# Reordering the second attention's decay arguments and moving a bf16 split from GpSimd to VectorE

## The edit

In the loop, TensorE issues the arguments of the next pair ahead of the products of the pair before, and the mask and row matmuls of `arg` alternate by bank. ScalarE takes the next exponential before the numerator, and the copies of late transposes move behind the square and the next block's normalisation. The split of the second half into bf16 parts goes from GpSimd, iterations 12 and 13, to VectorE, in iteration 12 right behind the scan; the first half's split stays on VectorE.

```diff
--- before.py
+++ after.py
@@ -1308,18 +1308,6 @@
         g = self.EARLY + (i - 2) // 2
         return g if i % 2 == 0 and self.EARLY <= g < 16 else None
 
-    def three_parts(self, w, hf, kind):
-
-        s, e, rest = self.s, w.e, self.gates[:, hf, 0] if kind else self.t1[:, hf]
-        n = 10 * hf + 5 * kind
-        w.wait_ge(s["scan"], 8 * hf + 7)
-        for i in range(3):
-            w.wait_ge(s["parts"], n + 2 * i)
-            e.tensor_copy(self.parts[:, hf, kind, i, :], rest).then_inc(s["parts"], 1)
-            if i < 2:
-                w.wait_ge(s["parts"], n + 2 * i + 1)
-                e.tensor_tensor(rest, rest, self.parts[:, hf, kind, i, :], ALU.subtract).then_inc(s["parts"], 1)
-
     def kt_landed(self, w, p):
         w.wait_ge(self.s_ctx[p % 3], 16 * (p // 3 + 1))
 
@@ -1454,7 +1442,6 @@
                 w.wait_ge(s["qt_sb"], 2 * self.EARLY)
             for b in range(2):
                 e.matmul(psum[:, 2 + b, :], self.ident16[:, :], self.mask16[:, :, :].rearrange("p n t -> p (n t)"), start=True, stop=False)
-            for b in range(2):
                 r = e.matmul(psum[:, 2 + b, :], self.a_row[0:35, p % 2, :], self.m_row[0:35, p % 2, b].rearrange("r n t -> r (n t)"),
                              start=False, stop=True)
             r.then_inc(s["arg"], 1)
@@ -1502,6 +1489,8 @@
             made = self.late_group(i - 2)
             if made is not None:
                 gates(made)
+            if i + 1 < self.NP:
+                arg(i + 1)
             if 0 <= i - 1:
                 weighted(i - 1)
             if made is not None:
@@ -1511,8 +1500,6 @@
                     turn(self.late_group(i - n), n)
             if i == 14:
                 columns(1)
-            if i + 1 < self.NP:
-                arg(i + 1)
             if i == 24:
                 self.fw.pe_rows(w, 7)
             if i == 26:
@@ -1597,14 +1584,10 @@
         for i in range(self.NP + 13):
             if self.late_group(i - 2) is not None:
                 gates(self.late_group(i - 2))
-            if 0 <= i - 1 < self.NP:
-                numerator(i - 1)
-            for n in range(2):
-                if self.late_group(i - n) is not None:
-                    turned(self.late_group(i - n), n)
             if i + 1 < self.NP:
                 decay_exp(i + 1)
             if 0 <= i - 1 < self.NP:
+                numerator(i - 1)
                 square(i - 1)
             if 0 <= i - 11 < self.NP:
                 next_normed(i - 11)
@@ -1620,6 +1603,9 @@
                 self.fw.act_normalise(w, 3, self.minus)
             if i == self.NP + 11:
                 self.fw.act_cast(w, 1)
+            for n in range(2):
+                if self.late_group(i - n) is not None:
+                    turned(self.late_group(i - n), n)
             if i == 11:
                 log_forget(1)
             if i == 14:
@@ -1663,6 +1649,18 @@
             w.wait_ge(s["scan"], 8 * hf + 6)
             e.tensor_scalar(self.t1[:, hf], gf, -1.0, None, ALU.mult).then_inc(s["scan"], 1)
 
+        def three_parts(hf):
+
+            w.wait_ge(s["scan"], 8 * hf + 7)
+            for kind, rest in ((0, self.t1[:, hf]), (1, self.gates[:, hf, 0])):
+                n = 10 * hf + 5 * kind
+                for i in range(3):
+                    w.wait_ge(s["parts"], n + 2 * i)
+                    e.tensor_copy(self.parts[:, hf, kind, i, :], rest).then_inc(s["parts"], 1)
+                    if i < 2:
+                        w.wait_ge(s["parts"], n + 2 * i + 1)
+                        e.tensor_tensor(rest, rest, self.parts[:, hf, kind, i, :], ALU.subtract).then_inc(s["parts"], 1)
+
         def maximum(hf):
             e.tensor_tensor(self.t2[:, hf], self.cs[:, hf], self.gates[:, hf, 1], ALU.add).then_inc(s["scan"], 1)
 
@@ -1727,8 +1725,7 @@
                 log_forget(0)
             if b == 41:
                 scan(0)
-                self.three_parts(w, 0, 0)
-                self.three_parts(w, 0, 1)
+                three_parts(0)
                 maximum(0)
         for i in range(self.NP + 13):
             if i < self.NP:
@@ -1760,6 +1757,7 @@
                 log_forget(1)
             if i == 12:
                 scan(1)
+                three_parts(1)
                 maximum(1)
             if i in (22, 23):
                 self.fw.dve_max(w, i - 22)
@@ -1807,8 +1805,6 @@
                 factor((i - 3) // 2)
             if 0 <= i - 4 < self.LAST:
                 scaled(i - 4)
-            if i in (12, 13):
-                self.three_parts(w, 1, i - 12)
             for q, (first, size) in enumerate(sh.GROUPS[3]):
                 if first + size == 2 * (i - 6) + 2:
                     next_moments(q)
```

## The computation

```python
log_fg = jax.nn.log_sigmoid(fg)
cs = jnp.cumsum(log_fg, axis=2)
log_fg_mat = jnp.where(ltr, cs - jnp.swapaxes(cs, 2, 3), -jnp.inf)
log_D = log_fg_mat + jnp.swapaxes(ig, 2, 3)
max_log_D = jnp.max(log_D, axis=-1, keepdims=True)
D = jnp.exp(log_D - max_log_D)
qk = jnp.einsum('bhsd,bhtd->bhst', qh, kh) / jnp.sqrt(jnp.float32(DH))
C = qk * D
normalizer = jnp.maximum(jnp.abs(jnp.sum(C, axis=-1, keepdims=True)), jnp.exp(-max_log_D))
h = jnp.einsum('bhst,bhtd->bhsd', C / (normalizer + EPS), vh)
...
x = x + jnp.tanh(g_xattn[1]) * layernorm_per_head(h) * outnorm_scale
```

## Baseline

| | |
|---|---|
| measured time, median of 3 runs | 1381.65 us (1380.04 to 1381.99) |
| profiled execution | 1381.65 us, its span 1379.8 us |
| TensorE busy over the span | 1260.7 us (91%) |
| VectorE busy | 1149.2 us (83%) |
| ScalarE busy | 1033.1 us (75%) |
| GpSimd busy | 771.2 us (56%) |
| mean of one, from 1000 to 1150 us: exponential L1561, ScalarE | 1024 ns |
| numerator L1568 and L1570, ScalarE | 175 and 592 ns |
| copy of a late transpose L1538, ScalarE | 598 ns |
| product with the decay L1678, VectorE | 1219 ns |
| power L1791, GpSimd | 3223 ns |

### Profiler output for the unedited kernel

One profiled execution on the slowest core, in us unless ns is written; L12 is line 12 of the kernel. 1 busy time (PEld: TensorE's weight loads), 2 busy tenths in 40 slices (PEclk: granted clock), 3 DMA queues, 4 the chain that ended last, 5 costly groups with the idle time before them and its releaser, 6 DMA issues.

```text
span 1379.8 us, 31029 instructions
## 1 busy us (share of the span) xinstructions
PE 1260.7 (91%) x11617; PEld 898.5 (65%) x11672; DVE 1149.2 (83%) x1878; ACT 1033.1 (75%) x1739; POOL 771.2 (56%) x1235
## 2 busy tenths in 40 slices
PE   4699999999999999999978999999889898488898
PEld 2467777776777777777645666666768677244376
DVE  3488888888888888888878999988558899979888
ACT  2288788787788777887747888888555656699897
POOL 2157686867768687776774443322305876878000
PEclk8699999999999999999969999999999978699999
DMA  9576767767676776766300000000455374048099
GB/s 152 110 148 121 136 131 150 136 118 151 122 140 133 136 143 120 125 123 113 89 27 1 1 1 2 1 1 1 136 155 150 82 183 110 12 206 343 14 404 375
DMA packets 124965, 165.73 MB, mean 120 GB/s; under 512 B 47362, under 2 KB 78210, under 8 KB 120450
## 3 DMA queue, kind: packets, MB, share of 16 engines
q1 hardware_dynamic: 124048, 162.95, 49.6%
q10 hardware_dynamic: 768, 0.79, 0.5%
HBM read 76.07 MB, written 35.65 MB: 81 GB/s over the span
## 4 chain that ended last, share of the span: by engine, by line
PE 57%; DVE 13%; ACT 11%; DMA 5%; issue 5%; SPq 4%; POOL 3%; ACTq 0%; DVEq 0%; POOLq 0%
PE psum L580 9%; PE psum L591 8%; PE psum L567 4%; PE psum L625 4%; PE psum L999 4%; DMA ctx_t<-in_ctx_t 4%; PE psum L555 4%; PE psum L1030 3%; ACT f_gelu L2092 3%; PE psum L1022 3%; PE psum L608 3%; SPq L396 3%; ACT f_gelu L2084 3%; PE psum L529 2%; PE psum L1481 2%
## 5 line engine op out<-in xcount | busy, mean ns | idle before, releaser
L779 DVE TENSOR_REDUCE neg_max<-psum 128x8 f32<-128x1024 f32 x256 | 312.9, 1222 | 77.7 <-PE psum L567 77.5
L708 ACT ACTIVATE exp_t<-psum 128x512 f32<-128x512 f32 x512 | 279.1, 601 | 116.1 <-PE psum L580 114.1
L886 POOL TENSOR_TENSOR rs<-rs,minus_half 128x16 f32<-128x16 f32 x64 | 186.3, 2911 | 5.0
L580 PE MATMUL psum<-q_stack,k_stack 50*128 50x128 f32 x2048 | 171.4, 286 | 2.6 <-ACT exp_t L708 2.5
L580 PEld LDWEIGHTS psum<-q_stack,k_stack 50*128 50x128 f32 x2048 | 136.9, 189 | 56.3 <-issue 38.8
L591 PE MATMUL psum<-exp_t,v_pad 128*32 128x256 f32 x2048 | 139.6, 391 | 0.0
L567 PE MATMUL psum<-k_stack,q_stack 48*128 48x256 f32 x1024 | 120.4, 311 | 15.2 <-DVE neg_max L779 11.3
L999 PE MATMUL psum<-f_w,f_xqt 128*128 128x512 bf16 x482 | 117.5, 385 | 9.5 <-DVE f_hid L1135 7.7
L90 DVE BATCH_NORM_STATS2 norm_stats<-x_state 128x6 f32<-128x256 f32 x256 | 98.4, 413 | 11.2 <-DMA x_state<-in_x 11.1
L697 ACT ACTIVATE q_stack<-psum 128x512 fp32r<-128x512 f32 x128 | 76.2, 595 | 28.4 <-PE psum L555 28.4
L1135 DVE SCALAR_TENSOR_TENSOR f_hid<-psum,f_sup,f_act 128x1024 f32<-128x1024 f32 x64 | 81.9, 1279 | 17.3 <-ACT f_act L1071 14.5
(11 more groups left out here) (236 smaller groups left out, 3059.3 us busy)
## 6 DMA issues: line engine op xcount, KB each, us to landing
k_stack<-k_hi SPq DMA_DIRECT2D x252, 128.0 KB, 4.4
g_scratch<-f_gelu SPq DMA_DIRECT2D x18, 1024.0 KB, 4.3
k_stack<-k_lo SPq DMA_DIRECT2D x126, 128.0 KB, 4.5
f_gelu<-g_scratch SPq DMA_DIRECT2D x12, 1024.0 KB, 11.7
ctx_t<-in_ctx_t SPq DMA_DIRECT2D x32, 256.0 KB, 5.2
x_state<-in_x SPq DMA_DIRECT2D x16, 512.0 KB, 6.3
v_in<-in_ctx SPq DMA_DIRECT2D x32, 256.0 KB, 4.2
v_scratch<-v_in SPq DMA_DIRECT2D x32, 256.0 KB, 4.4
```

What stands on the lines that cost most here:

```text
L580: r = e.matmul(psum[:, 2 + j, o:o + P], self.k_st[rows, b // 2 % self.NK, pair // 2 % 2, pair % 2, i, pair // 4, b % 2, :], self.q_st[rows ...
L708: e.activation(self.prob[:, n % 3, j].rearrange("p n w t -> p (n w t)"), psum[:, 2 + j, :], ACT.Exp).then_inc(s["exp"], 1)
L779: e.tensor_reduce(self.negm[:, b % 2, :, :, 2 * u:2 * u + 2].rearrange("p j w n -> p j n w"), psum[:, 0:2, :].rearrange("p j (n w k) -> p ...
L886: e.tensor_tensor(self.rs[:, i], self.rs[:, i], self.expo[:, :], ALU.pow).then_inc(s["pool"], 1)
```

## Timing with the edit

Change in run time: +0.56%.

The change made the kernel slower: 1389.4 us median of 6 runs (1385.3 to 1391.53) against 1380.85 us (1379.15 to 1383.15), a ratio of 1.0056 with a 95% interval of 1.0036 to 1.0076. The profiled execution after took 1385.16 us with a span of 1383.3 us, so it lies at the fast end of its runs. The profiled execution before, 1381.65 us, lies in the middle of its own; its mean granted clock of 0.956 is the lowest of the eight profiles of this study (0.962 to 0.974 in the others).

The account below looks back on a forecast made before the run. In the second attention's paired loop TensorE was taken to set the pace up to about 1072 us, VectorE afterwards. Terms -1 -1 +1.5 -3, about -3.5 us, gave 1378 us, 8 in 10 between 1371 and 1385.

Parts of the forecast that it names:

- The interleaved mask and argument matmuls are the same four.: TensorE's list in the second attention's paired loop: alternating masks and row products leaves the same four matmuls; no cost counted.
- The arguments before the products let the exponential start earlier; that costs TensorE nothing.: Paired loop: exponential starts some 2 us earlier, free for TensorE, shortening VectorE's waits; worth perhaps 1 us.
- The late copies: ScalarE, where TensorE is full: copies after the square stall TensorE 0.8 us four times; 1.5 us counted after VectorE's payback.
- The split: VectorE behind the scan, 1090 to 1110 us: 3.7 idle us mostly go against 2.8 us new work; gain about 1 us.
- The clock: 1130 to 1150 us, clock 0.69, two iterations about 7 us instead of 5: 3 us come back if removed stall helps.
- The strongest contrary case: Clock falls as before or longer, late copies stall TensorE in full, VectorE's 2.8 us are all added: 1385 us.

## Review

### Why the prediction was wrong

The forecast was 1378 us, slightly faster, with a range of 1371 to 1385; the kernel took 1389.4.

**The main cause.** In the loop's first eleven pairs of sequences TensorE sets the pace, and the new order of its list makes the same matmuls take longer. Measured from one start of VectorE's product of scores and decay to the next, with pairs counted from 0, pairs 0 to 11 took 50.39 us before and 57.80 after, +7.4 us. Single edits account for it. Moving the next pair's argument (the mask and row matmuls, with its exponential on ScalarE) ahead of the product with the values, alone, on the kernel before: +3.4 us. Alternating masks and row products, alone, on the kernel before: +2.1 us. The copies of late transposes behind the square, read from the changed kernel with the copies put back ahead: 0.45 us in each of four pairs, 1.8 us. Their sum is 7.3 us. Moving the split, alone, changed these pairs by 0.02 us.

**"The interleaved mask and argument matmuls are the same four."** As a reason to count nothing for them, this step failed. They are the same four, but the bf16 matmul behind one with the other operand starts 0.32 us after it, and the second of a grouped pair some 0.22 us after the first (before, 1046.28 and 1046.50). Grouped, the four take 1.08 us behind the scores, alternating 1.28, which is 0.20 us a pair, measured in both directions: 4.76 to 4.56 us a plain pair (one without gate matmuls) with the alternation taken out of the changed kernel, 4.25 to 4.46 with it put into the old one. A weight load of the mask's operand took 95 ns in the median. The difference of 0.1 us at each of two further switches is the size of such a load, and the reading is that it isn't hidden there. The Trainium skill, page "TensorE: Matmul & The Clock Gate", section "Part 3: Packing small matmuls — row/col tiling", says that a load overlaps a running matmul only where the row group differs, and its section "LDWEIGHTS (loading the stationary operand)" makes a load of 128 columns an estimated 107 ns. The exposed 0.1 us agree with the second. With the first this case agrees only in part, and the measurement decides: the grouped matmuls use the same rows too, and their loads did not show. Whether what hides them is the equal shape or the equal weights was not tried.

**"The arguments before the products let the exponential start earlier; that costs TensorE nothing."** This step failed, and it is the largest miss: -1 us was counted, and +3.4 us came in the first eleven pairs. In the old list the scores followed the row products, and two of them started beside a row product. In the new list the scores follow transposes of 128 rows or the product with the values, and the argument follows the scores with a mask of 128 rows; the starts show nothing side by side, and a plain pair grew from 4.25 to 4.56 us with this edit alone: 0.22 us of the 0.31 lie between the first of these matmuls and the last, and 0.09 us in the step from the transposes to the scores. Why the overlap was possible is an inference from the operands: 35 rows for a row product and 64 for a score matmul, whose partitions are taken from either half, so that the two can use separate rows of the array. No edit put the scores back beside a row product with the argument still ahead, so that the lost overlap makes the 0.22 us is read from the starts and not tested by itself. The Trainium skill, page "TensorEngine Tiling (Array Packing)", section "Key Properties", says that different tiles can load and multiply in parallel, and the timeline of the kernel before agrees, with both kinds of matmul started within 0.01 us at 1046.3 us. Besides, an argument that stands earlier needs its rows earlier: the queue spends 2.7 us on issuing one pair's four row transfers, and with the argument moved alone TensorE waited 0.5 us for them at pair 4 (5.08 us, against 4.56 for a plain pair). Every kernel with the argument ahead had such a pair, 3 or 4, of 5.08 to 7.48 us; no kernel with the argument in its old place had one. The earlier exponential bought nothing where TensorE was full.

**The late copies.** The mechanism was right, the stall mis-sized and the payback wrong. The forecast was 0.8 us four times, of which half would come back; each stall cost 0.45 us. None of it came back in those pairs, as VectorE was no longer near its limit there: it was busy 16.34 of 20 us. That the 1.8 us measured come close to the 1.5 counted is luck: two errors that cancel.

**The split.** The prediction let most of VectorE's 3.7 idle us come back against 2.8 us of new work, a gain of about 1 us. The direction of both terms was right and the first too large. With the split moved alone, VectorE got 2.87 us more in pair 13, and pair 16 fell only from 7.59 to 5.82 us; pairs 13 to 17 took 29.94 us instead of 28.77, +1.2 us, in this kernel and in the changed one alike. The time was 0.9995 of before, which can't be told from no change. What was missed is how the two parts hang together: with the argument ahead and the split left on GpSimd, pair 16 took 11.2 us, since TensorE's in-order list holds the product with the values behind the argument that waits for its rows, and ahead of the next scores. Behind that wait the granted clock was 0.50, and the product took 3.66 us instead of 1.96 at full clock. In the changed kernel the moved split removes 5.4 us at pair 16 (11.22 to 5.80), a loss that the moved argument would otherwise make.

**The clock.** The reading of the row failed. The two pairs of about 7 us between 1130 and 1150 us, for which the clock of 0.69 was blamed and 3 us of recovery counted, took 7.19 and 6.90 us before and 6.91 and 6.89 after, at a clock of 0.95. VectorE takes the maxima of the next block's weights there, as the chain of waits of the changed kernel shows:

```profile
1142.67 2.19 DVE f_wmax L1838
...
1149.57 2.19 DVE f_wmax L1838
```

What the low clock cost before is seen in pair 22 (5.47 us, 4.70 after) and pair 23 (7.19, 6.91 after), 1.05 us together. There VectorE waited for the scores (waiter, releaser, total us, times, longest us; kernel before, 1125 to 1150 us):

```profile
DVE a_dec L1678 <- PE psum L1470: 1.4, 2, 0.7
```

That the change brought these 1.05 us is not shown. The kernels of all six experiments show the same two short pairs, among them the kernel before with the alternation alone (4.71 and 6.90, at a clock of 0.84 from 1130 to 1150 us) and with the split alone (4.71 and 6.90, at 0.83). The kernel before was profiled once, and its low clock there may belong to that one execution.

**The sum.** The forecast was -1 for the split, -1 for the exponential, +1.5 for the copies and -3 for the clock. Measured in the pairs, it was +1.8 for the copies, and +3.4 and +2.1 for the argument's place and the alternation, where a gain or 0 had been counted; +1.2 for the split in pairs 13 to 17; -1.1 that pair 12 gave back; and -1.05 in pairs 22 and 23, under a clock that may be chance. Together that is about +6.4 us, as much as the loop grew; the medians differ by 8.5 us, with an interval of 5.0 to 10.5. The strongest contrary case, 1385 us, had only the copies, VectorE's work and the clock in it, and so was too low as well. If the 1.05 us are chance, the change costs about 7.4 us in the loop. What of the 8.5 us lies beyond that is within the scatter and stays open.

### What to carry to other kernels

Where TensorE is full, the neighbours of a matmul are part of its price: look at the starts in its timeline for loads that stay hidden between equal operands and for matmuls of few rows that start beside others, before reordering "the same" work. An operation moved ahead in an in-order list takes its own waits along and puts all behind it under them; so check that what feeds it (here the row transfers) is early enough. And a slow stretch at a low clock is no proof that the clock made it slow: look first for work that the stretch alone has, here a 2.19 us reduction on the engine that set the pace. A gap that fills up is no proof of a gain either: here the moved split was itself what filled it, 2.38 us of the 19.12.

### What the runs showed of the hardware

- Four bf16 matmuls of 512 columns took 1.08 us with equal operands side by side and 1.28 us alternating between 128 and 35 rows, at full clock.
- Score matmuls of 64 rows started within 0.01 us of a product of 35 rows: from the first mask to the end of the scores 1.95 us, against 2.17 us for scores, masks and row products (1.09, 0.54 and 0.54) where they did not overlap.
- Behind an idle TensorE the granted clock was lower: after a wait of 5.9 us for the rows, with the argument moved alone, it was 0.50, and the 16 matmuls of the product with the values took 3.66 us instead of 1.96 at full clock.
- A higher granted clock bought little once VectorE paced: from 1130 to 1150 us it was 0.69 before and 0.95 after, and pairs 22 and 23 together differ by 1.05 us; at 0.83, with the split moved alone, they were already as short as after.
